# One wide denominator product per chunk, with the reciprocal of the whole tile on VectorE, in place of narrow denominators and a spreading product

## The chip, the cores and the metric

The kernel runs on one core of a Trainium2 chip. The metric is the device time of one execution in microseconds, lower is better.

## The reference

The computation is one transformer layer on 2048 tokens of width 128: attention and a mixture of experts side by side, both on the layer-normed input, added to the input. The change lies in the attention.

```
q, k, v = heads(xn @ Wq), heads(xn @ Wk), heads(xn @ Wv)      # 16 heads of 64
scores = einsum('bhqd,bhkd->bhqk', q, k) + rel_emb[buckets]   # bias by distance
attn = softmax(scores, axis=-1)
out = einsum('bhqk,bhkd->bhqd', attn, v).reshape(B, S, H * Dh) @ Wo
x = x + out + ffn(xn)
```

## The kernel before

Attention goes over 8 pairs of heads. The two heads of a pair stand in the two halves of the partitions. In a pair the queries go in 4 chunks of 512 (`QB`), and in a chunk the keys go in 16 tiles of 128, two to a block, so a chunk has 8 blocks, b = 0 to 7.

In each block TensorE writes, in this order: one tile of row maxima (`mb`, line 569, for a chunk ahead), the scores of two key tiles (`sc`, line 587, four float32r terms for two heads), a second tile of row maxima, then at most one task that uses the bank `pb`, and last the product of probabilities and values (`ob`, line 593) of the block before. `mb` is one buffer: before each tile of maxima TensorE waits until VectorE has reduced the last one (`mb_done`). VectorE goes through the same list in order: the reduction of the first `mb` tile (line 986 for a plain tile, lines 990 and 991 for one near the diagonal), the additions of the near bias to the scores (line 1026, in some blocks), the reduction of the second, and then what the `pb` task leaves to it. ScalarE takes the exponentials into a ring of 8 tiles `probs`, and GpSimd adds them up into `p_sum` (lines 503 and 506), whose sum over the partitions is the softmax denominator of each query.

Which `pb` task stands in which block is a table, `pb_tasks`: key, query and value projections for the next pair or chunk (KEY, QRY, VAL; `project_in` line 553, `values_in` line 562), the row of maxima (MROW, line 577), and the finish of the chunk before, whose tasks are DEN in block 3, SPREAD in block 4 and PROJ in block 6. A `pb` task waits until the one before has been read (`pb_done`). The last pair has SORTED tasks (line 688, 8 of them) in its free slots, from block 4 of chunk 1 on, in order: transposes of the sorted tokens for the experts.

- DEN (`denominators`, line 602): 16 products with one column of ones as the moving side, which leave the denominators in 8 columns of `pb`, queries on the partitions. VectorE takes the reciprocal of these 8 columns into `rden` (line 1070).
- SPREAD (`spread`, line 610): 8 products of `rden`, broadcast, with the identity, which put the reciprocals on all 64 rows of each head, queries along the columns. VectorE multiplies this 128x512 tile by the stored output `o_raw` (`normalise`, line 1032).
- PROJ (`project_out`, line 619): the product with Wo, added to `y` by VectorE (line 1037).

The DEN tasks number 31 in the loops (none in chunk 0 of the first pair). A 32nd, with its SPREAD and PROJ, stands behind the loops, in front of the experts. "The chunk of block 3" below is the chunk whose scores run at that time.

Of the kernel before, what the change touches and what calls it, by code (L numbers as in the profile page):

```python
# [11 lines left out]
P = 128  # L12
# [10 lines left out]
CH = S // QB  # L23
TC = QB // P
HALF = P // 2
# [24 lines left out]
CW = TILES + MT  # L50


KEY, QRY, VAL, DEN, SPREAD, PROJ, MROW, SORTED = range(8)


def near_window(c, kt):
# [70 lines left out]
def pb_tasks(first, last):  # L127

    out = {(c, b): None for c in range(CH) for b in range(BLOCKS)}
    for c in range(CH):  # L130
        if not last:
            for k, b in enumerate((1, 5)):
                out[c, b] = (KEY if c < 2 else VAL, 2 * (c % 2) + k)
        if not (last and c + 2 >= CH):
            out[c, 2] = (QRY, c + 2)
        if not (first and c == 0):
            out[c, 3] = (DEN, c - 1)
            out[c, 4] = (SPREAD, c - 1)
            out[c, 6] = (PROJ, c - 1)
        if not (last and c + 1 >= CH):  # L140
            out[c, 7] = (MROW, c + 1)
    if last:
        free = [q for q in out if out[q] is None and q > (1, 2)]
        for m in range(XG):
            out[free[m]] = (SORTED, m)
    return out
# [5 lines left out]

PB_ALL = sum(1 for v in pb_tasks(False, False).values() if v)

PB_SKIP = 3


def max_before(i, c, b):
# [14 lines left out]
def build(nc, x, wq, wk, wv, wo, rel_emb, router_w, w1, b1, w2, b2, consts, out):  # L173
    ctx = ExitStack()
    with ctx:
# [42 lines left out]
        wait_carrier = sb("wait_carrier", [P, 4])  # L218
        probs = [sb(f"probs{r}", [P, 2, QB]) for r in range(RING)]
        p_sum = [sb(f"p_sum{p}", [P, 2, QB]) for p in range(2)]  # L220
        rden = sb("rden", [P, 2 * TC])
        o_raw = sb("o_raw", [P, QB])
        o_norm = sb("o_norm", [P, QB])
        wo_sb = sb("wo_sb", [P, 2, D])
# [75 lines left out]
        probs_used = sem("probs_used")  # L300
        p_summed = sem("p_summed")
        o_stored = sem("o_stored")
        mb_ready = sem("mb_ready")
        mb_done = sem("mb_done")
        pb_ready = sem("pb_ready")
# [221 lines left out]
        def _(pe):  # L527
# [67 lines left out]
                mm.then_inc(probs_used, 1)  # L595

            def denominators(c):
                for h in range(2):
                    for t in range(TC):
                        for half in range(2):  # L600
                            at = t * P + half * HALF
                            mm = pe.matmul(pb[rows(half), h * TC + t:h * TC + t + 1], p_sum[c % 2][:, h, at:at + HALF],  # L602
                                           ones[:, 0:1], start=True, stop=True, tile_position=(0, half * HALF))
                return mm

            def spread():

                for t in range(TC):
                    for h in range(2):
                        mm = pe.matmul(pb[rows(h), t * P:(t + 1) * P],  # L610
                                       rden[:, h * TC + t:h * TC + t + 1].to_broadcast([P, HALF]), ident[:, :],
                                       start=True, stop=True, tile_position=(0, h * HALF))
                return mm

            def project_out(w):
# [36 lines left out]
            def pb_task(i, par, first, last, c, b):  # L652
                tasks = pb_tasks(first, last)
                if tasks[c, b] is None:
                    return
                kind, m = tasks[c, b]
                done = pb_count(tasks, c, b)
                if done or not first:

                    pe.wait_ge(pb_done, pb_before(i, first) + done)  # L660
                if kind == KEY:
                    if m == 0:

                        pe.wait_ge(w_in[1 - par], 24 * (i + (3 if par else 2)))
                    mm = project_in(pb, KEY, m, 1 - par)
                elif kind == QRY:
                    further, chunk = pair_of(m)
                    mm = project_in(pb, QRY, chunk, par if not further else 1 - par)
                elif kind == VAL:
                    mm = values_in(pb, m, wqkv[:, 1 - par, VAL, :])  # L670
                elif kind == DEN:

                    pe.wait_ge(p_summed, RING + UNITS * i + T * c)
                    mm = denominators(m % CH)
                elif kind == SPREAD:
                    mm = spread()
                elif kind == PROJ:
                    if m == 0:
                        pe.wait_ge(wo_in[par], 8 * (i + (1 if par else 2)))
                    mm = project_out(wo_sb[:, 1 - par if m < 0 else par, :])  # L680
                elif kind == MROW:
                    pe.wait_ge(mcol_done, CH * i + m + 1)
                    mm = maxima_row()
                else:
                    if m == 0:
                        pe.wait_ge(xs_in, 16)
                    for t in range(TC * m, min(TC * (m + 1), MT)):
                        mm = pe.transpose(pb[:, (t % TC) * P:(t % TC + 1) * P], xs[:, t, :], ident[:, :])
                mm.then_inc(pb_ready, 1)
# [51 lines left out]
            pe.wait_ge(p_summed, RING + UNITS * PAIRS)  # L741
            denominators(CH - 1).then_inc(pb_ready, 1)
            pe.wait_ge(pb_done, pb_before(PAIRS - 1, False) + LAST_PB + 1)
            spread().then_inc(pb_ready, 1)
            pe.wait_ge(pb_done, pb_before(PAIRS - 1, False) + LAST_PB + 2)
            project_out(wo_sb[:, 1, :]).then_inc(pb_ready, 1)
            pe.wait_ge(pb_done, pb_before(PAIRS - 1, False) + LAST_PB + 3)

            def hidden(u, n, count):
                pe.wait_ge(tile_in[u], count)  # L750
# [126 lines left out]
        def _(dve):  # L877
# [150 lines left out]

            def normalise(stored):

                dve.wait_ge(o_stored, stored)
                return dve.tensor_tensor(o_norm[:, :], pb[:, :], o_raw[:, :], ALU.mult)

            def add_projected(c):
# [4 lines left out]
            def pair(i, par, first, last):  # L1039
                maxes, pbt = max_tasks(last), pb_tasks(first, last)  # L1040
                highs = [0]

                def max_task(c, b, k):
                    if k >= len(maxes[c, b]):
                        return
                    ahead, n = maxes[c, b][k]
                    further, chunk = pair_of(c + ahead)
                    done = max_before(i, c, b) + k + 1
                    if near_block(*MAX_ORDER[chunk][n]) and (n == 0 or not near_block(*MAX_ORDER[chunk][n - 1])):
                        dve.wait_ge(emax_in, 32 * (i + further + 1))  # L1050
                    row_maxima(chunk, n, done)
                    if n == MAXES - 1:
                        chunk_maxima(i + further, chunk, done, CH * i + c + 2)

                for c in range(CH):
                    for b in range(BLOCKS):
                        max_task(c, b, 0)
                        for k in range(BLOCK):
                            near(i, c, BLOCK * b + k)
                        max_task(c, b, 1)  # L1060
                        if pbt[c, b]:
                            kind, m = pbt[c, b]
                            ready = pb_before(i, first) + pb_count(pbt, c, b) + 1
                            if kind in (KEY, QRY):
                                highs[0] += 1
                                dve.wait_ge(pb_high, HIGHS * i + highs[0])
                                low(pb, kind, m % CH, 1 - par).then_inc(pb_done, 1)
                            elif kind == DEN:
                                dve.wait_ge(pb_ready, ready)
                                dve.reciprocal(rden[:, :], pb[:, 0:2 * TC]).then_inc(pb_done, 1)  # L1070
                            elif kind == SPREAD:
                                dve.wait_ge(pb_ready, ready)
                                normalise(CH * i + c).then_inc(pb_done, 1)
                            elif kind == PROJ:
                                dve.wait_ge(pb_ready, ready)
                                add_projected(m % CH)
                            elif kind == SORTED:
                                n = min(TC * (m + 1), MT) - TC * m
                                dve.wait_ge(pb_ready, ready)
                                dve.tensor_copy(xsT[:, QB * m:QB * m + n * P], pb[:, 0:n * P]).then_inc(pb_done, 1)  # L1080

            pairs(dve, pair)
            dve.wait_ge(pb_ready, pb_before(PAIRS - 1, False) + LAST_PB + 1)
            dve.reciprocal(rden[:, :], pb[:, 0:2 * TC]).then_inc(pb_done, 1)
            dve.wait_ge(pb_ready, pb_before(PAIRS - 1, False) + LAST_PB + 2)
            normalise(CH * PAIRS).then_inc(pb_done, 1)
            dve.wait_ge(pb_ready, pb_before(PAIRS - 1, False) + LAST_PB + 3)
            add_projected(CH - 1)

            def expert_tile(u, n):  # L1090
# [7 lines left out]
            for n in range(MT // 4 * 4, MT):  # L1098
                expert_tile(n % 4, n)

            dve.wait_ge(pb_done, pb_before(PAIRS - 1, False) + LAST_PB + 3)
            for t in range(T):
                dve.wait_ge(gathered[t // TC], 16 * TC)
                dve.scalar_tensor_tensor(out=y[:, t, :], in0=xn[:, t, :], scalar=gate[:, t:t + 1], in1=y[:, t, :],
# [53 lines left out]
```

## Time and profile before

| | us |
|---|---|
| median of 3 runs (1538.38 to 1540.89) | 1540.3 |
| the profiled execution, its own time | 1537.89 |
| its span | 1536.0 |
| TensorE busy in it | 1443.2 |
| VectorE busy | 928.9 |
| GpSimd busy | 1176.3 |
| ScalarE busy | 684.2 |

The span is that of the instructions; the execution's own time has 1.9 us around it. A chunk takes some 42 us, a pair 167 us.

### The profile page before, as it was taken

To read this page: it belongs to the slowest core of one execution; us is meant where nothing else is said; L and a number is where in the kernel's file an instruction comes from. 1 tells how busy PE (TensorE), PEld (TensorE's weight loads), DVE (VectorE), ACT (ScalarE), POOL (GpSimd) and SP (SyncE) were. 2 spreads that over 40 slices of the span, in tenths; PEclk is the share of its full clock that TensorE was granted. 3 is DMA by queue.
4 is the path that set the end of the run, shared out by engine and by line. 5 is a ranking of instruction groups with operands and counts; after the bars stand their busy time and mean duration, and the time that the engine had idled before them with its cause. 6 is when DMAs were issued, how large, how long until landed. Compare 5 with 4: busy or idle time off the path is not lost.

```text
span 1536.0 us, 29788 instructions
## 1 busy us (share of the span) xinstructions
PE 1443.2 (94%) x10877; PEld 835.6 (54%) x10878; DVE 928.9 (60%) x1956; ACT 684.2 (45%) x1011; POOL 1176.3 (77%) x532
## 2 busy tenths in 40 slices
PE   6489999999999999999999999999999999998992
PEld 3245555555555555555555555555555555554781
DVE  4657666667567666776666656766677666760111
ACT  3044545444445444544455445544455445443330
POOL 0468888888988888888888898888888888888003
PEclk8689999999999999999999999999999999999555
DMA  6000010000000010001000000001000110010242
GB/s 159 27 1 6 1 53 1 3 6 32 22 3 6 2 52 3 8 1 53 1 3 6 32 23 3 7 1 53 1 3 1 53 51 1 1 29 1 82 123 70
DMA packets 40220, 37.85 MB, mean 25 GB/s; under 512 B 6961, under 2 KB 36017, under 8 KB 40050
## 3 DMA queue, kind: packets, MB, share of 16 engines
q1 hardware_dynamic: 39058, 33.87, 7.5%
q0 software_dynamic: 1024, 2.10, 0.5%
q8 instruction: 91, 1.49, 0.4%
q14 instruction: 47, 0.39, 0.1%
HBM read 29.91 MB, written 6.05 MB: 23 GB/s over the span
## 4 chain that ended last, share of the span: by engine, by line
PE 87%; DVE 6%; issue 4%; POOL 2%; DMA 1%; ACT 0%; SPq 0%; POOLq 0%; DVEq 0%; ACTq 0%
PE sc L587 29%; PE ob L593 27%; PE mb L569 11%; PE pb L553 4%; DVE mx L986 3%; PE pb L602 2%; PE pb L610 2%; PE pb L577 2%; PE pb L562 2%; PE sc L752 2%; PE pb L619 1%; PE ob L764 1%; PE pb L764 1%; POOL xs L515 1%; POOL p_sum L506 1%
## 5 line engine op out<-in xcount | busy, mean ns | idle before, releaser
L506 POOL TENSOR_TENSOR p_sum<-p_sum,probs 128x1024 f32<-128x1024 f32 x448 | 1066.1, 2380 | 127.9 <-ACT probs L828 66.7
L986 DVE TENSOR_REDUCE mx<-mb 128x2 f32<-128x1024 f32 x336 | 410.8, 1223 | 218.1 <-PE mb L569 218.1
L593 PE MATMUL ob<-probs,v_sb 128*64 128x512 f32 x2048 | 486.0, 596 | 0.0
L830 ACT ACTIVATE probs<-sc 128x1024 f32<-128x1024 f32 x256 | 248.7, 1023 | 357.8 <-PE sc L587 204.1
L991 DVE CUSTOM_DVE_ANT_0 mb<-mb,max_tables_sb 128x512 f32<-128x512 f32 x352 | 236.7, 710 | 158.1 <-issue 158.1
L827 ACT ACTIVATE probs<-sc,e_near 128x512 f32<-128x512 f32 x256 | 176.1, 688 | 298.3 <-PE sc L587 191.4
L569 PE MATMUL mb<-k_hi,q_hi 64*128 64x512 f32 x1024 | 238.9, 461 | 39.0 <-DVE mx L986 26.4
L569 PEld LDWEIGHTS mb<-k_hi,q_hi 64*128 64x128 f32 x1024 | 97.9, 187 | 270.2 <-issue 150.2
L593 PEld LDWEIGHTS ob<-probs,v_sb 128*64 128x64 f32 x2048 | 136.5, 137 | 193.4 <-issue 182.4
L587 PE MATMUL sc<-q_hi,k_hi 64*128 64x512 f32 x1024 | 203.9, 393 | 0.0
L587 PE MATMUL sc<-q_lo,k_hi 64*128 64x512 f32 x1024 | 203.3, 392 | 0.0
L587 PE MATMUL sc<-m_row,one_row 64*128 64x512 f32 x1024 | 203.0, 390 | 0.0
L587 PE MATMUL sc<-q_hi,k_lo 64*128 64x512 f32 x1024 | 202.9, 391 | 0.0
L828 ACT ACTIVATE probs<-sc,e_near 128x512 f32<-128x512 f32 x256 | 175.6, 686 | 0.0
L503 POOL TENSOR_TENSOR p_sum<-probs 128x1024 f32<-128x1024 f32 x32 | 76.6, 2394 | 87.4 <-ACT probs L828 87.4
L1026 DVE TENSOR_TENSOR sc<-sc,e_near 128x436 f32<-128x436 f32 (+2 forms) x176 | 109.4, 638 | 27.5 <-PE sc L587 24.4
L587 PEld LDWEIGHTS sc<-m_row,one_row 64*128 64x128 f32 x1024 | 97.6, 185 | 21.4
L587 PEld LDWEIGHTS sc<-q_hi,k_lo 64*128 64x128 f32 x1024 | 97.7, 185 | 21.2
L587 PEld LDWEIGHTS sc<-q_lo,k_hi 64*128 64x128 f32 x1024 | 97.4, 185 | 20.7
L587 PEld LDWEIGHTS sc<-q_hi,k_hi 64*128 64x128 f32 x1024 | 97.4, 186 | 18.7 <-issue 4.1
L515 POOL DMA_INDIRECT xs<-sorted_outputs,slot_u x16 | 15.1, 947 | 95.5 <-DMA sorted_outputs<-xs 90.9
L553 PE MATMUL pb<-wide,wqkv 128*64 128x512 f32 x232 | 62.6, 618 | 0.0
(117 smaller groups left out, 951.8 us busy)
## 6 DMA issues: line engine op xcount, KB each, us to landing
max_tables_sb<-bias_by_distance SPq DMA_DIRECT2D x16, 576.0 KB, 4.4
w_sb<-in_L_ffn_w SPq DMA_DIRECT2D x58, 128.0 KB, 2.1
e_near<-bias_by_distance SPq DMA_DIRECT2D x16, 384.0 KB, 4.3
sorted_tokens<-zeros SPq DMA_DIRECT2D x1, 1856.0 KB, 13.3
sorted_outputs<-xs SPq DMA_DIRECT2D x7, 256.0 KB, 2.4
out<-y SPq DMA_DIRECT2D x1, 1024.0 KB, 5.1
wqkv<-in_L_attn_Wk SPq DMA_DIRECT2D x8, 64.0 KB, 2.0
wqkv<-in_L_attn_Wq SPq DMA_DIRECT2D x8, 64.0 KB, 2.5
```

Source lines behind the costliest of these rows:

```text
L503: pool.tensor_tensor(s[:, :, :], ring(r - 1)[:, :, :], ring(r)[:, :, :], ALU.add).then_inc(p_summed, 2)
L506: pool.tensor_tensor(s[:, :, :], s[:, :, :], ring(r)[:, :, :], ALU.add).then_inc(p_summed, 1)
L553: mm = pe.matmul(bank[rows(h), :], wqkv[:, wpar, kind, rows(h)], tokens[:, c * QB:(c + 1) * QB], start=True, stop=True, tile_position=(0, ...
L569: mm = pe.matmul(mb[:, h, :], q_hi[rows(h), t * P:(t + 1) * P], k_hi[kpar][rows(h), (CH - 1 - b) * QB:(CH - b) * QB], start=True, stop=Tru ...
L587: mm = pe.matmul(sc[u % 2][:, h, :], k[rows(h), :], q[rows(h), :], start=(n == 0), stop=(n == len(terms) - 1), tile_position=(h * HALF, 0))
L593: mm = pe.matmul(ob[rows(h), :], v_sb[vpar][:, u, rows(h)], ring(T * c + u)[:, h, :], start=(u == 0), stop=(u == T - 1), tile_position=(0, ...
L827: act.activation(p[:, 0, :], s[:, 0, :], ACT.Exp, bias=near_right[0])
L828: act.activation(p[:, 1, :], s[:, 1, :], ACT.Exp, bias=near_right[1]).then_inc(exp_done, 1)
L830: act.activation(p[:, :, :], s[:, :, :], ACT.Exp).then_inc(exp_done, 1)
L986: dve.tensor_reduce(mx[c % 2][:, :, at, b], mb[:, :, :], AX.X, ALU.max).then_inc(mb_done, 1)
L991: r = dve.tensor_tensor_reduce(mb[:, h, :], mb[:, h, :], e_max[h][:, col:col + QB], 1.0, LOW, ALU.add, ALU.max, accum_out=mx[c % 2][:, h, ...
L1026: dve.tensor_tensor(s[:, :, a:b], s[:, :, a:b], e_near[:, :, version, col:col + b - a], ALU.add).then_inc(near_added, 1)
```

## The change

DEN becomes two products, one for each head, with a 64-column block of ones as the stationary side and all 512 columns of `p_sum` as the moving side: each denominator then stands on all 64 rows of its head. VectorE takes the reciprocal of the whole 128x512 tile, PSUM to PSUM in place, waits for it through a new semaphore `rden_done`, and multiplies at once by `o_raw`. SPREAD, its slot, `rden` and the narrow reciprocal are gone. The slots of the other tasks stay, except that the last pair's SORTED tasks also take the slots that SPREAD leaves.

```diff
-KEY, QRY, VAL, DEN, SPREAD, PROJ, MROW, SORTED = range(8)
+KEY, QRY, VAL, DEN, PROJ, MROW, SORTED = range(7)
...
             out[c, 3] = (DEN, c - 1)
-            out[c, 4] = (SPREAD, c - 1)
             out[c, 6] = (PROJ, c - 1)
...
-PB_SKIP = 3
+PB_SKIP = 2
...
             def denominators(c):
+
                 for h in range(2):
-                    for t in range(TC):
-                        for half in range(2):
-                            at = t * P + half * HALF
-                            mm = pe.matmul(pb[rows(half), h * TC + t:h * TC + t + 1], p_sum[c % 2][:, h, at:at + HALF],
-                                           ones[:, 0:1], start=True, stop=True, tile_position=(0, half * HALF))
-                return mm
-
-            def spread():
-
-                for t in range(TC):
-                    for h in range(2):
-                        mm = pe.matmul(pb[rows(h), t * P:(t + 1) * P],
-                                       rden[:, h * TC + t:h * TC + t + 1].to_broadcast([P, HALF]), ident[:, :],
-                                       start=True, stop=True, tile_position=(0, h * HALF))
+                    mm = pe.matmul(pb[rows(h), :], ones[:, 0:HALF], p_sum[c % 2][:, h, :], start=True, stop=True,
+                                   tile_position=(0, h * HALF))
                 return mm
...
             def normalise(stored):
 
+                dve.reciprocal(pb[:, :], pb[:, :]).then_inc(rden_done, 1)
                 dve.wait_ge(o_stored, stored)
+                dve.wait_ge(rden_done, stored)
                 return dve.tensor_tensor(o_norm[:, :], pb[:, :], o_raw[:, :], ALU.mult)
...
                             elif kind == DEN:
                                 dve.wait_ge(pb_ready, ready)
-                                dve.reciprocal(rden[:, :], pb[:, 0:2 * TC]).then_inc(pb_done, 1)
-                            elif kind == SPREAD:
-                                dve.wait_ge(pb_ready, ready)
                                 normalise(CH * i + c).then_inc(pb_done, 1)
...
             denominators(CH - 1).then_inc(pb_ready, 1)
             pe.wait_ge(pb_done, pb_before(PAIRS - 1, False) + LAST_PB + 1)
-            spread().then_inc(pb_ready, 1)
+            project_out(wo_sb[:, 1, :]).then_inc(pb_ready, 1)
             pe.wait_ge(pb_done, pb_before(PAIRS - 1, False) + LAST_PB + 2)
-            project_out(wo_sb[:, 1, :]).then_inc(pb_ready, 1)
-            pe.wait_ge(pb_done, pb_before(PAIRS - 1, False) + LAST_PB + 3)
```

VectorE, blocks 3 and 4 of chunk 0 in a pair of the loop, before: the second maxima reduction of block 3, its `pb` task, and block 4 to its task. What stands in brackets are the semaphores of a wait.

```order
L986 TENSOR_REDUCE mx<-mb 128x2 [waits mb_ready]
L1069 REGISTER_ALU
L1070 RECIPROCAL rden<-pb 128x8 [waits pb_ready]
L984 REGISTER_ALU
L986 TENSOR_REDUCE mx<-mb 128x2 [waits mb_ready]
L984 REGISTER_ALU
L986 TENSOR_REDUCE mx<-mb 128x2 [waits mb_ready]
L1072 REGISTER_ALU
L1032 TENSOR_TENSOR o_norm<-pb,o_raw 128x512 [waits o_stored,pb_ready]
```

And now:

```order
L970 TENSOR_REDUCE mx<-mb 128x2 [waits mb_ready]
L1055 ISA
L1015 RECIPROCAL pb<-pb 128x512 [waits pb_ready]
L1018 TENSOR_TENSOR o_norm<-pb,o_raw 128x512 [waits rden_done,o_stored]
L968 REGISTER_ALU
L970 TENSOR_REDUCE mx<-mb 128x2 [waits mb_ready]
L968 REGISTER_ALU
L970 TENSOR_REDUCE mx<-mb 128x2 [waits mb_ready]
```

The first maxima reduction of block 4 now stands behind a reciprocal of 512 columns and a multiplication; the multiplication has left the end of block 4. The changed file is shorter above these lines, so L970 here is L986 there.

TensorE, blocks 3 and 4 of chunk 0 in a pair of the loop, from the second maxima tile of block 3 (the first `mb` row) to the first of block 5 (the last), before:

```order
L569 MATMUL mb<-k_hi,q_hi 128x512 x2
L660 REGISTER_ALU
L673 REGISTER_ALU
L602 MATMUL pb<-ones,p_sum 64x1 x16
L593 MATMUL ob<-probs,v_sb 64x512 x4
...
L569 MATMUL mb<-k_hi,q_hi 128x512 x2
L610 MATMUL pb<-ident,rden 64x128 x8
L593 MATMUL ob<-probs,v_sb 64x512 x4
L702 REGISTER_ALU
L569 MATMUL mb<-k_hi,q_hi 128x512 x2
```

And now:

```order
L568 MATMUL mb<-k_hi,q_hi 128x512 x2
L661 REGISTER_ALU
L599 MATMUL pb<-p_sum,ones 64x512 x2
L592 MATMUL ob<-probs,v_sb 64x512 x4
...
L568 MATMUL mb<-k_hi,q_hi 128x512 x2
L592 MATMUL ob<-probs,v_sb 64x512 x4
L688 REGISTER_ALU
L568 MATMUL mb<-k_hi,q_hi 128x512 x2
```

The second maxima tile of block 4 is followed by the values product at once; DEN is two products (x2) where it was 16.

## Rows read from the trace of the kernel before

**Rows 1.** The page, its first part: busy us, share, instructions.

```profile
PE 1443.2 (94%) x10877; PEld 835.6 (54%) x10878; DVE 928.9 (60%) x1956; ACT 684.2 (45%) x1011; POOL 1176.3 (77%) x532
```

**Rows 2.** Chain of waits, chunk 0 of a middle pair: start, us, what.

```profile
602.43 1.03 PE pb L602 x32
603.46 1.77 PE ob L593 x8
...
607.76 1.02 PE pb L610 x16
608.79 1.72 PE ob L593 x8
...
613.00 1.01 PE pb L553 x4
```

**Rows 3.** Chain of waits, blocks 7 and 0, the same pair.

```profile
622.77 1.23 DVE mx L986
624.04 0.50 PE mb L569 x2
...
629.81 1.87 PE ob L593 x8
```

**Rows 4.** VectorE's groups by form: count, busy us, mean ns, idle before.

```profile
L1026 DVE TENSOR_TENSOR sc<-sc,e_near 128x692 f32<-128x692 f32 x64 | 56.4, 882 | 5.5 <-PE sc L587 2.4
...
L1026 DVE TENSOR_TENSOR sc<-sc,e_near 128x180 f32<-128x180 f32 x48 | 16.8, 349 | 17.1 <-PE sc L587 17.1
L1070 DVE RECIPROCAL rden<-pb 128x8 f32<-128x8 f32 x31 | 6.1, 198 | 4.7 <-PE pb L602 4.7
...
L909 DVE RECIPROCAL gate<-total 128x16 f32<-128x16 f32 x1 | 0.3, 253 | 0.0
```

**Rows 5.** Timeline, VectorE, chunk 0: start, us, instruction, idle before it.

```profile
603.62 0.20 DVE L1070 RECIPROCAL rden<-pb 128x8 f32<-128x8 f32 x1
605.71 1.23 DVE L986 TENSOR_REDUCE mx<-mb 128x2 f32<-128x1024 f32 x1 [1.90 <-PE mb L569]
...
608.95 0.68 DVE L1032 TENSOR_TENSOR o_norm<-pb,o_raw 128x512 f32<-128x512 f32 x1
```

**Rows 6.** Timeline, VectorE, chunks 1, 2 and 3 of the same pair.

```profile
645.84 0.20 DVE L1070 RECIPROCAL rden<-pb 128x8 f32<-128x8 f32 x1
647.91 1.23 DVE L986 TENSOR_REDUCE mx<-mb 128x2 f32<-128x1024 f32 x1 [1.87 <-PE mb L569]
650.57 1.22 DVE L986 TENSOR_REDUCE mx<-mb 128x2 f32<-128x1024 f32 x1
...
688.28 0.20 DVE L1070 RECIPROCAL rden<-pb 128x8 f32<-128x8 f32 x1
...
729.26 0.20 DVE L1070 RECIPROCAL rden<-pb 128x8 f32<-128x8 f32 x1
```

**Rows 7.** Chain of waits, SPREAD in chunks 1, 2 and 3.

```profile
649.96 1.02 PE pb L610 x16
...
691.93 1.02 PE pb L610 x16
...
733.39 1.02 PE pb L610 x16
```

**Rows 8.** Chain of waits, a SORTED task of the last pair.

```profile
1362.78 0.59 PE pb L688 x4
```

**Rows 9.** Timeline, GpSimd, the last chunk of the last pair.

```profile
1383.04 34.18 POOL L506 TENSOR_TENSOR p_sum<-p_sum,probs 128x1024 f32<-128x1024 f32 x14 [0.96 <-ACT probs L830]
```

**Rows 10.** Chain of waits, the 32nd denominators, behind the loops.

```profile
1417.36 1.89 PE pb L602 x32
...
1419.28 0.22 DVE rden L1084
...
1421.56 0.70 DVE o_norm L1032
```

**Rows 11.** Windows: stretch, its us, busy us of PE, PEld, DVE, ACT, POOL, granted clock.

```profile
1412.00:1417.00 5.00, 0.40 (x2) 0.00 (x0) 0.00 (x0) 0.60 (x1) 4.84 (x3) 0.95 0.00 0
```

More of the change, by code:

```diff
@@ L220, in build @@
         p_sum = [sb(f"p_sum{p}", [P, 2, QB]) for p in range(2)]
-        rden = sb("rden", [P, 2 * TC])
         o_raw = sb("o_raw", [P, QB])
@@ L302, in build @@
         o_stored = sem("o_stored")
+        rden_done = sem("rden_done")
         mb_ready = sem("mb_ready")
@@ L674, in pb_task @@
                     mm = denominators(m % CH)
-                elif kind == SPREAD:
-                    mm = spread()
                 elif kind == PROJ:
@@ L1069, in pair @@
                                 dve.wait_ge(pb_ready, ready)
-                                dve.reciprocal(rden[:, :], pb[:, 0:2 * TC]).then_inc(pb_done, 1)
-                            elif kind == SPREAD:
-                                dve.wait_ge(pb_ready, ready)
                                 normalise(CH * i + c).then_inc(pb_done, 1)
@@ L1083, in _ @@
             dve.wait_ge(pb_ready, pb_before(PAIRS - 1, False) + LAST_PB + 1)
-            dve.reciprocal(rden[:, :], pb[:, 0:2 * TC]).then_inc(pb_done, 1)
+            normalise(CH * PAIRS).then_inc(pb_done, 1)
             dve.wait_ge(pb_ready, pb_before(PAIRS - 1, False) + LAST_PB + 2)
-            normalise(CH * PAIRS).then_inc(pb_done, 1)
-            dve.wait_ge(pb_ready, pb_before(PAIRS - 1, False) + LAST_PB + 3)
             add_projected(CH - 1)
@@ L1099, in _ @@
                 expert_tile(n % 4, n)
-            dve.wait_ge(pb_done, pb_before(PAIRS - 1, False) + LAST_PB + 3)
+            dve.wait_ge(pb_done, pb_before(PAIRS - 1, False) + LAST_PB + 2)
             for t in range(T):
```

## The prediction

> **What bounds the kernel now.** The page first: TensorE is busy for 94% of the span, GpSimd for 77%, VectorE for 60% [rows 1]. The chain of waits next: in a middle chunk it is an unbroken run of TensorE pieces, each `pb` task between scores and values [rows 2]. So what leaves TensorE's list is worth its own length, and what makes TensorE wait costs in full. Where it waits for VectorE the chain shows the form of it: a maxima reduction of 1.23 us ends at 624.00, and the next `mb` tile starts 0.04 us later and takes 0.50 until the next piece [rows 3]. Third the timeline of VectorE around DEN: after the narrow reciprocal it is idle for 1.90 us, then reduces the first maxima tile of block 4 [rows 5]. TensorE needs that reduction for its second tile. This is the slack into which the wide reciprocal must fit.
>
> All sums below are against the profiled execution's own 1537.9 us, 2.4 us under the median of the runs.
>
> **TensorE.** DEN, 16 products with one column, takes 1.03 us and the values behind it 1.77. The wide form has the shape of a key projection, 64 stationary columns and 512 moving ones, two products, which takes 1.01, and values behind such a task take 1.72 [rows 2]. That is 0.07 us less for each DEN. SPREAD takes 1.02 and its values 1.72 [rows 2]. In a block without a task the values take 1.87 [rows 3], so the empty slot saves 1.02 + 1.72 - 1.87 = 0.87. Together 0.94 us for each chunk.
>
> Of the 31 in the loops the last counts for nothing: from 1383.0 on GpSimd adds 14 tiles without a break, in 34.18 us [rows 9], and TensorE waits for it at the end. So 30 x 0.94 = **28.2 us less**.
>
> SORTED tasks move up: they take block 4 of chunks 1 and 2, so seven instead of five stand before the last chunk, in which GpSimd hides them. Two of 0.59 us [rows 8] come onto the path: **1.2 us more**.
>
> **The reciprocal.** A reciprocal of 8 columns takes 198 ns, one of 16 takes 253 [rows 4]. The difference gives 55 / 8 = 6.9 ns for a column and 143 ns around them. For an ordinary VectorE operation, in place in PSUM like this one, 180 columns take 349 ns and 692 take 882: 1.04 ns a column and 162 around [rows 4]. So the reciprocal is some six times slower for each column. I take 0.143 + 512 x 0.00688 = **3.66 us**.
>
> No row has a long one, so the bounds are these. From below: the 8-column row over the ordinary 162 ns, (198 - 162) / 8 = 4.5 ns, gives 2.47 us. From above: eight ordinary column times, 8.3 ns, which with the 16-column row leaves 120 ns around, gives 4.38 us. I take the value between, as it alone goes through both reciprocal rows. The 8 columns are read from PSUM and the 16 from SBUF, and this difference is where the slope could be off.
>
> The Trainium skill, VectorE: DVE Perf Modes, section "Walkthrough: the 8-slice pipeline in each mode", says that the reciprocal runs a divide step with a repeat count of 8. This speaks against a wide reciprocal; taken as eight column times it would be the upper bound, and the slope of the rows is a little below it.
>
> **What waits for it.** On VectorE the wide reciprocal starts where the narrow one does. The multiplication behind it takes 0.68 us [rows 5], and the new wait costs some 0.02, as between two VectorE steps elsewhere; I put in 0.69 for both, since neighbours overlap a little. Queued behind are the first maxima reduction of block 4, 1.23 us, and then the near additions. `mb` is one buffer, so TensorE's second tile waits: end of the reduction + 0.04 + 0.50, as in [rows 3]. The next TensorE piece in block 4, which was SPREAD, then starts at: start of the reciprocal + 3.66 + 0.69 + 1.77 = start + 6.12.
>
> - Chunk 0: 603.62 + 6.12 = 609.74 against 607.76 [rows 2, 5]: 1.98 us late.
> - Chunk 1: 645.84 + 6.12 = 651.96 against 649.96 [rows 6, 7]: 2.00.
> - Chunk 2: 688.28 + 6.12 = 694.40 against 691.93: 2.47. VectorE starts later here, behind a near addition.
> - Chunk 3: 729.26 + 6.12 = 735.38 against 733.39: 1.99.
>
> The 30 are 7, 8, 8 and 7 of these: 13.9 + 16.0 + 19.8 + 13.9 = 63.6 us. In chunk 1 two near additions stand between the two reductions, and with SPREAD gone the second is late too. The first reduction moves from 647.91 to 645.84 + 4.35 = 650.19, by 2.28, so the second ends at 650.57 + 2.28 + 1.22 = 654.07 [rows 6]. TensorE's values end at 651.96 + 1.87 = 653.83. With 0.54 and 0.43 for the `mb` tile after a wait and without one, that is 0.35 more, seven times (the last pair has a SORTED task there): 2.5 us. Sum of the waits: **66.0 us more**.
>
> The exponentials of blocks 4 and 5 come later by the same amount and bind nothing else. GpSimd needs 2.4 us a tile and the chunk grows, so its load falls. The last chunk of the last pair has no maxima, so its reciprocal is free.
>
> **The tail.** From the start of the last DEN to its multiplication now: 1421.56 - 1417.36 = 4.20 us, at half clock, and the reciprocal in it took 0.22 [rows 10]. Then: DEN 2.02 (twice the 1.01 above), 3.66, and some 0.04 of waits, 5.72: **1.5 us more**.
>
> **Sum:** 1537.9 - 28.2 + 1.2 + 66.0 + 1.5 = 1578.4; with the median of the runs a little above the profiled execution I say **1579 us**. In other words: the change takes 0.94 us from each chunk's TensorE list and puts a wait of 2.1 into it. A reciprocal of 2.35 us would be the break-even (40.5 / 31 = 1.31 below the 3.66), and below about 1.7 nothing would wait in chunks 0, 1 and 3.
>
> **Rivals.**
>
> 1. *The reciprocal runs at the ordinary rate* (the case on the other side). Then it takes 0.162 + 512 x 0.00104 = 0.69 us, and start + 0.69 + 0.69 + 1.77 lies before the next piece in all four chunks: 606.77 against 607.76 in chunk 0. VectorE hides everything. The tail gets 1.5 shorter. 1537.9 - 28.2 + 1.2 - 1.5 = 1509. For it: only two short forms were measured, one from each memory, and a fixed cost could explain part. Against it: ordinary operations differ by 8 ns between 8 and 16 columns, not by 55. Chance 0.08.
>
> 2. *Eight column times, 4.38 us.* Everything as in the forecast, with 0.72 us more at 31 places: 1579 + 22 = 1601. For it: the rule named above, and a slope of 6.9 that could be too low if the reading from PSUM costs more around it. Chance 0.20.
>
> 3. *The low end, 2.47 us*: 1.19 less at 31 places: 1579 - 37 = 1542, a tie. It needs the 8-column row to be right and the 16-column row to be wrong. Chance 0.06, as at other values below 2.6.
>
> 4. *The clock falls in the new gaps.* If TensorE ran at 1.2 GHz for the 4.3 us of work of one block behind each gap, 30 x 4.3 = 129 us would come on top, 1708. Against it: in a stretch of 5 us in which TensorE was busy for 0.40, the granted clock was 0.95 in the mean [rows 11], so it stood at the upper level, 2.4 GHz, through most of a gap twice as long as the new ones. Chance 0.02.
>
> That the change doesn't do what it says is excluded by the lists above: SPREAD is gone, DEN is two products. The forecast, a reciprocal between 3.0 and 4.1 us, has 0.64.
>
> **How the numbers follow.** The forecast's own range is 1558 to 1593 (3.0 and 4.1 us at 31 places). To hold 8 in 10 it must reach rival 2, so up to 1603, and I take the low end at 1552, which leaves out rivals 1, 3 and 4. No change can be told from a difference under about 0.2%, 3 us. Faster is rival 1 and a little of rival 3: 0.10. Same is the middle of rival 3: 0.03. Slower is the rest: 0.87.
>
> **What would show it.** Right: a group of wide reciprocals with a mean of 3.0 to 4.1 us, x32; no group for `rden` or SPREAD; the wide DEN at 1.01 us in the chain; in block 4 the chain passing from TensorE over the reciprocal, the multiplication and the maxima reduction back to TensorE, with gaps of some 2.0 us, 2.5 in chunk 2; TensorE's idle time up by about 65 us and the granted clock as before. Wrong: a reciprocal under 1 us and a chain that stays on TensorE (rival 1); a clock under 1.0 in blocks 4 and 5 (rival 4); or the right reciprocal with smaller gaps, which would mean that there is slack in VectorE's list that I have not counted.

## The result and the profile after

The changed kernel takes 1577.14 us (median of 4 runs, 1576.24 to 1577.49) against 1539.34 us for the kernel before (1536.0 to 1540.89). The ratio is 1.024, with an interval from 1.023 to 1.026: slower by 38 us. The forecast was 1579. Every run below has its own repeats of the kernel before beside it, with medians from 1537.6 to 1539.0 us. One of the six executions of before_held (experiment 4) took 3681 us, more than twice as long as the others; its ratio leaves it out, and without it the median stands 0.1 us lower. The profiled execution of the changed kernel took 1577.44 us, against 1537.89 before. Its page, first part:

```profile
PE 1430.6 (91%) x9469; PEld 787.7 (50%) x9470; DVE 1016.9 (65%) x1956; ACT 684.3 (43%) x1011; POOL 1175.8 (75%) x532
```

Against [rows 1] TensorE is busy for 12.6 us less in a span that is 39.6 us longer: the span grew by waits. TensorE's idle time is up by 52.2 us, where the prediction had about 65. VectorE is busy for 88 us more. The wide reciprocal is the reason (groups by form, as in [rows 4]):

```profile
L1015 DVE RECIPROCAL pb<-pb 128x512 f32<-128x512 f32 x32 | 107.4, 3357 | 20.9 <-PE pb L599 20.9
```

The chain of waits in chunk 0 of the same pair as in [rows 2], from the scores of block 3 (first row) to the values product of block 4 (last row):

```profile
613.36 1.84 PE sc L586 x16
615.19 0.24 PE mb L568 x2
...
616.60 3.37 DVE pb L1015
...
620.67 1.23 DVE mx L970
621.90 0.04 issue
621.94 0.50 PE mb L568 x2
622.44 1.87 PE ob L592 x8
```

The reader sees the step that was foretold. The chain leaves TensorE, runs over the reciprocal and the maxima reduction of block 4, and comes back 0.04 us after it. The reciprocal starts at 616.60 and the next TensorE piece at 622.44: 5.84 us, where the forecast had 6.12 with a reciprocal of 3.66 (5.82 with the measured 3.36). TensorE's timeline has the gap itself in brackets, for chunk 0 and for chunk 2:

```profile
621.94 0.50 PE L568 MATMUL mb<-k_hi,q_hi 64*128 64x512 f32 x2 [1.52 <-DVE mx L970]
...
707.67 0.51 PE L568 MATMUL mb<-k_hi,q_hi 64*128 64x512 f32 x2 [2.02 <-DVE mx L970]
```

The prediction expected gaps of 2.0 and 2.5 us. Each is 0.5 us shorter: 0.3 is the shorter reciprocal, and the rest is that the `mb` tile behind the gap takes 0.50 us and not 0.24, which belongs to the lateness but not to the gap.

One thing was not foretold. In chunk 2 the same piece of the chain goes on like this:

```profile
702.41 3.28 DVE pb L1015
...
706.40 1.23 DVE mx L970
...
707.67 0.51 PE mb L568 x2
708.17 3.08 PE ob L592 x8
711.26 0.72 PE mb L568 x2
```

The values take 3.08 us, not 1.87. The windows of TensorE (stretch, its length, TensorE's busy us, granted clock, DMA) say why. These are 5 us behind the gap of chunk 2, one row for each pair:

```profile
192.00:197.00 5.00, 5.00 (x20) 0.66 0.00 0
363.00:368.00 5.00, 4.72 (x16) 0.66 0.00 0
535.00:540.00 5.00, 4.97 (x32) 1.00 0.01 2
708.00:713.00 5.00, 5.00 (x22) 0.66 0.00 0
879.00:884.00 5.00, 4.63 (x16) 0.66 0.00 2
1053.00:1058.00 5.00, 5.00 (x24) 0.66 0.00 0
1224.00:1229.00 5.00, 4.83 (x18) 0.66 0.01 2
1394.00:1399.00 5.00, 4.82 (x16) 0.66 0.00 2
```

In seven of eight pairs the granted clock fell to the lower level, 1.2 GHz, for 3.4 us: 5 x 0.66 = 3.3, which is 1.6 at full and 3.4 at half. TensorE had stood still for 1.9 to 2.0 us before it, while the gaps of the other chunks are 1.5 or 1.6 us.

To see where the time went, take the start of the scores of every block (line 587, now 586) in both timelines and sum the differences by block, over all chunks up to the last one of the last pair:

| place | after less before, us | forecast |
|---|---|---|
| block 3, DEN | -2.2 | -2.1 |
| blocks 4 and 5 | +44.9 | +41.1 (-26.1 + 1.2 + 66.0) |
| block 7 | -4.2 | 0 |
| other blocks | +0.2 | 0 |
| the last DEN, its reciprocal, until the multiplication | +1.3 | +1.5 |

The sum is 40.0, the spans differ by 39.6.

### The profile page after: what moved, and what is told of

The parts are those of the page before. It is cut to its first block, busy times and chain, and to the rows that moved or that the text cites. A ratio compares the mean times of both kernels' runs of the same rounds, so it can differ in the third digit from the quotient of the medians.

```text
span 1575.6 us, 26918 instructions
## 1 busy us (share of the span) xinstructions
PE 1430.6 (91%) x9469; PEld 787.7 (50%) x9470; DVE 1016.9 (65%) x1956; ACT 684.3 (43%) x1011; POOL 1175.8 (75%) x532
## 4 chain that ended last, share of the span: by engine, by line
PE 70%; DVE 17%; issue 7%; POOL 3%; ACT 1%; DMA 1%; DVEq 0%; SPq 0%; POOLq 0%; ACTq 0%
PE sc L586 23%; PE ob L592 22%; PE mb L568 10%; DVE mx L970 7%; DVE pb L1015 7%; PE pb L552 3%; PE pb L576 2%; PE pb L561 2%; POOL p_sum L505 2%; PE sc L736 2%; PE pb L607 1%; DVE sc L1010 1%; PE ob L748 1%; PE pb L748 1%; POOL xs L514 1%
## 5 line engine op out<-in xcount | busy, mean ns | idle before, releaser
L970 DVE TENSOR_REDUCE mx<-mb 128x2 f32<-128x1024 f32 x336 | 410.5, 1222 | 166.5 <-PE mb L568 166.5
L592 PE MATMUL ob<-probs,v_sb 128*64 128x512 f32 x2048 | 495.2, 605 | 0.0
L1015 DVE RECIPROCAL pb<-pb 128x512 f32<-128x512 f32 x32 | 107.4, 3357 | 20.9 <-PE pb L599 20.9
```

Source lines behind the costliest of these rows:

```text
L592: mm = pe.matmul(ob[rows(h), :], v_sb[vpar][:, u, rows(h)], ring(T * c + u)[:, h, :], start=(u == 0), stop=(u == T - 1), tile_position=(0, ...
L970: dve.tensor_reduce(mx[c % 2][:, :, at, b], mb[:, :, :], AX.X, ALU.max).then_inc(mb_done, 1)
L1015: dve.reciprocal(pb[:, :], pb[:, :]).then_inc(rden_done, 1)
```

## The experiments

The theory (A): TensorE's list did get 28 us shorter, and the wide reciprocal, which stands in front of the maxima reduction of block 4, costs what it exceeds the slack by. Beside it (K): the gap in chunk 2 lets the clock fall. The rivals stand in each expectation.

### 1. TensorE's part alone, and shorter reciprocals

```diff
-                dve.reciprocal(pb[:, :], pb[:, :]).then_inc(rden_done, 1)
+                dve.reciprocal(pb[:, 0:8], pb[:, 0:8]).then_inc(rden_done, 1)
```

with 8, 256 or 384 columns.

> The changed kernel with the reciprocal cut to the first 8 of the 512 columns of the tile (the other columns are multiplied without it, so this part of the normalisation is left out). It keeps the wide DEN and the empty slot. Theory A (the whole loss is the time of the wide reciprocal, and TensorE's list did get 0.94 us a chunk shorter): no gap in block 4, 28 us under the kernel before, 1508 to 1512 us, TensorE idle in the loops as before (13 us). Rival B (the empty slot or the wide DEN brings nothing, because TensorE then waits for something else): within 5 us of the kernel before, 1535 to 1540.

> The changed kernel with the reciprocal on 256 of the 512 columns (the rest is multiplied without it). The 512 columns took 3.356 us; with 143 ns around them 256 should take 1.75. Theory A (start of the reciprocal + its time + 0.69 + 1.77 against the next TensorE piece): 0.1 us late in chunks 0, 1 and 3, 0.6 in chunk 2, so nearly all of the 28 us stays: 1515 to 1520 us and no fall of the clock. Rival C (the loss goes with the length of the reciprocal and has no slack ahead of it): half way between 1510 and 1577, 1543.

> The changed kernel with the reciprocal on 384 of the 512 columns (the rest is multiplied without it): 2.55 us. Theory A: 0.8 us less at 31 places than the full one and no fall of the clock, since the gap in chunk 2 is 1.2 us: 1577 - 25 - 11 = 1541, 1539 to 1545. Rival C (loss in proportion to the columns, from 1510 at 8): 1560.

Measured: 1521.4 us with 8 columns (ratio to the kernel before 0.9895, 0.987 to 0.992), 1524.6 with 256 (0.990, 0.988 to 0.992), 1545.7 with 384 (1.006, 1.004 to 1.007). The groups of the last two:

```profile
L1015 DVE RECIPROCAL pb<-pb 128x256 f32<-128x256 f32 x32 | 56.2, 1756 | 20.9 <-PE pb L599 20.9
```

```profile
L1015 DVE RECIPROCAL pb<-pb 128x384 f32<-128x384 f32 x32 | 81.8, 2557 | 20.9 <-PE pb L599 20.9
```

From 256 to 512 columns the reciprocal takes 1601 ns more, 6.25 ns a column, with 155 around. By the whole times 256 columns cost 3 us over 8, and the next 256 cost 53. But all three runs missed A's ranges on the slow side, w8 by 9 us, w256 by 5 and w384 by 1, and w8 spoke for neither side. Block by block against the kernel before, up to the last chunk, w8 gains 24.9 us in block 4 and 2.3 in block 3, as the sum said, and **loses 11.8 in block 7**, where nothing was changed. In the trace of w8 one operation had grown (group by form; before, the same group had a mean of 861 ns; in the changed kernel 650):

```profile
L983 DVE SCALAR_TENSOR_TENSOR mx_all<-right_side,max_tables_sb,mx 128x16 f32<-128x16 f32 x64 | 65.0, 1055 | 1.1
```

Block 7 moves by itself: it stands at +11.8 us with 8 columns, +2.3 with 256, +1.4 with 384 and -4.2 with 512, so the whole times mix two effects. Blocks 4 and 5 alone stand at -24.5, -14.3, +9.6 and +44.9. From 8 to 256 columns they lose 10.2 us, of 46 that the reciprocal grew at 30 places. The next 128 columns cost 23.9, and the last 128 cost 24.1 once the 11.2 us of the clock (experiment 2) are taken off; 128 columns at 6.25 ns and 30 places are 24.0. So Rival C falls: up to some 200 columns (an estimate from these steps) the reciprocal is hidden, and beyond that it costs its own length. At 256 columns chunk 2 already waits by 0.7 us and the others by 0.2 to 0.3.

### 2. The clock

```diff
-            def normalise(stored):
-
-                dve.reciprocal(pb[:, :], pb[:, :]).then_inc(rden_done, 1)
+            def normalise(stored, chunk=0):
+
+                dve.reciprocal(pb[:, 0:448 if chunk == 2 else QB], pb[:, 0:448 if chunk == 2 else QB]).then_inc(rden_done, 1)
...
-                                normalise(CH * i + c).then_inc(pb_done, 1)
+                                normalise(CH * i + c, c).then_inc(pb_done, 1)
```

> The changed kernel with the reciprocal on 448 columns in chunk 2 alone (64 columns there are multiplied without it), 0.40 us less. Theory K (the gap of 2.03 us in chunk 2, and it alone, lets TensorE's clock fall to half for 3.4 us, in 7 of 8 pairs, at some 1.5 us each): the gap becomes 1.6 as in the other chunks, the falls go, and the time falls by 3.2 + 11 = 14 us, to 1561 to 1565. Rival W (the clock falls for another reason, or its fall is hidden): 8 x 0.4 = 3.2 us less, 1573 to 1575, and the stretches at half clock stay.

Measured: 1569.8 us (ratio 1.020, 1.018 to 1.022), between the two. The windows behind the gap of chunk 2, of which three of eight stand here; the others read 1.00 too:

```profile
363.00:368.00 5.00, 5.00 (x42) 1.00 0.00 0
...
534.00:539.00 5.00, 5.00 (x44) 1.00 0.01 2
...
876.00:881.00 5.00, 4.87 (x32) 1.00 0.00 2
```

The clock no longer falls. Blocks 4 and 5 of chunk 2 add 8.5 us to the kernel before, where they added 22.9: 14.4 less. Of these 8 x 0.40 = 3.2 are the shorter reciprocal, and 11.2 the seven falls, 1.6 us each. That is K's number. It does not reach the total, as block 7 of chunk 2 takes back 6.1 us, the same effect as in w8.

The other way round, a longer gap in chunk 0:

```diff
                                 normalise(CH * i + c).then_inc(pb_done, 1)
+                                if c == 0:
+                                    dve.reciprocal(spare[:, 0:80], o_raw[:, 0:80])
```

> The changed kernel with 80 more columns of reciprocal (SBUF to a tile that nothing reads) behind the multiplication in chunk 0 alone, 0.6 us more. Theory K (a gap of about 2 us is enough for the clock to fall): the gap in chunk 0 grows from 1.5 to 2.1 us, and the clock now falls in chunk 0 too in most of 7 pairs: 7 x 0.6 + 7 x 1.5 = 15 us more, 1588 to 1594. Rival W (the fall has to do with something else in chunk 2, its near additions or maxima near the diagonal): 4 us more, 1580 to 1583, and no stretch at half clock behind chunk 0.

Measured: 1582.1 us (1.028, 1.027 to 1.030), under K's range and at the upper part of W's. The clock does fall behind chunk 0 now, in four pairs, one of which is

```profile
279.00:284.00 5.00, 4.93 (x18) 0.66 0.00 0
```

but behind chunk 2 only in three: seven in all as before, where 15 places had a gap of 2.0 us. So W is wrong about the place: chunk 2 is nothing special. K is wrong about the number: a gap of this length is not always followed by a fall. What decides among them stays open. In after_held (below) one fall even stood behind a gap of 1.55 us, in chunk 1 of the last pair.

### 3. VectorE's part alone

```diff
                                 dve.reciprocal(rden[:, :], pb[:, 0:2 * TC]).then_inc(pb_done, 1)
+                                dve.wait_ge(o_stored, CH * i + c)
+                                dve.reciprocal(spare[:, :], o_raw[:, :])
```

> The kernel before, with one reciprocal more: 512 columns from SBUF to SBUF (o_raw to a tile that nothing reads) right behind the narrow one in the 31 chunks of the loops. Nothing on TensorE is changed. Theory A (the wait comes from VectorE's list alone): start + 0.1 + 3.36 + 1.77 is 1.1 us late in chunks 0, 1 and 3 and 1.6 in chunk 2, 37 us in all: 1570 to 1577, no fall of the clock as no gap reaches 2 us. Rival D (a reciprocal in place in PSUM is slow because of PSUM, and one in SBUF takes some 0.7 us): no change, 1537 to 1541.

Measured: 1568.4 us (1.020, 1.018 to 1.022). The chain of waits in chunk 0 has the same form as in the changed kernel, with SPREAD (line 611) behind it:

```profile
613.53 1.94 DVE spare L1073
615.47 1.19 issue
616.67 1.18 DVE mx L987
617.84 0.04 issue
617.88 0.50 PE mb L570 x2
618.39 1.02 PE pb L611 x16
```

From SBUF the 512 columns take 3.30 us, so PSUM is not the reason, and D falls. Block 4 grows by 31.5 us where 37 were worked out (0.92 in chunk 0, 1.39 in chunk 2): each wait was put some 0.1 to 0.2 us too high. The time is 2 us under A's range, and it shows that VectorE's list alone is enough for such a loss.

### 4. The accident in block 7

`mx_all` is two small VectorE operations a chunk, whose operands all lie in SBUF. Here they are in the kernel before, both in one row, and GpSimd's addition beside them (timeline of chunk 0, in the pair of [rows 2]):

```profile
619.48 2.37 POOL L506 TENSOR_TENSOR p_sum<-p_sum,probs 128x1024 f32<-128x1024 f32 x1 [1.30 <-ACT probs L828]
```

```profile
620.09 1.94 DVE L999 SCALAR_TENSOR_TENSOR mx_all<-right_side,max_tables_sb,mx 128x16 f32<-128x16 f32 x2
```

GpSimd's addition ends at 621.85, and the pair's first operation, which began at 620.09, ends 0.03 us later; the second takes 0.22. This holds of all 31 long ones: each ends 0.03 or 0.04 us behind an addition. How long they are is a matter of when they come, and that moves with everything else. The Trainium skill, SBUF — State Buffer, section "Terms", says that VectorE and GpSimd share a port pair, that it is held for a full instruction and that "the loser **fully blocks**"; GPSIMD Engine Reference, section "1. Specifications", names VectorE instructions with two SBUF inputs among those that it contends with. These rows agree. The test takes one of the inputs from PSUM:

```diff
-                dve.wait_ge(mb_done, done)
+                dve.wait_ge(mb_done, done - 1)
+                dve.wait_ge(mx_last, chunks)
+                held = mb[:, 0, 0:2 * TC * CH].rearrange("p (h t b) -> p h t b", h=2, t=TC)
+                dve.tensor_copy(held, mx[c % 2][:, :, :, :]).then_inc(biased, 1)
+                dve.wait_ge(biased, chunks)
...
-                                                 scalar=max_right[h], in1=mx[c % 2][:, h, :, :],
+                                                 scalar=max_right[h], in1=held[:, h, :, :],
...
-                r.then_inc(biased, 1)
-                dve.wait_ge(biased, chunks)
+                r.then_inc(mb_done, 1)
+                dve.wait_ge(mb_done, done)
```

`mx_last` is signalled by the last reduction of a chunk in place of `mb_done`, which now follows the second operation.

> The kernel before with one thing changed: the two small VectorE operations that put the chunk's maxima together (mx_all, three SBUF operands, 32 of 64 of them stretched from 0.23 us to as much as 2.4) read the maxima from a copy in the bank mb instead of from SBUF, and mb is given back behind them. Computes everything. Theory G (with two inputs in SBUF they wait until GpSimd's running addition ends): all 64 take about 0.2 us, the excess of block 7 (1.06 us in chunk 0, 0.77 in chunk 1) goes for the most part, and 10 to 16 us are saved: 1522 to 1528. Rival H (they are slow for another reason, or the excess is the near additions' own): 1536 to 1542.

> The changed kernel with the same move of mx_all's inputs. Theory G: block 7 of chunk 0 loses its excess of 1.1 us, chunk 1 has none to lose here, the gaps and falls of the clock of block 4 stay: 8 to 11 us under the changed kernel, 1566 to 1570, so that the difference to before_held is the change without the accident of GpSimd's phase: 38 to 46 us by the sum with 3.36 us for the reciprocal (31) and seven falls of the clock (11). Rival H: no difference, 1575 to 1579.

> The reciprocal on 8 columns (the others are multiplied without it) and the same move of mx_all's inputs. Theory G: the 11.8 us that block 7 gained against the kernel before go, and with them the excess that was there before: 1494 to 1500, which is 28 us under before_held, as the first part of the sum says. Rival H (block 7 is late for want of VectorE time, and the empty slot is therefore worth only 17 us): 1517 to 1523.

Measured: before_held 1526.3 us (0.991, 0.989 to 0.993), after_held 1566.2 (1.018, 1.016 to 1.020), w8_held 1495.7 (0.973, 0.971 to 0.975). In before_held the group is

```profile
L1006 DVE SCALAR_TENSOR_TENSOR mx_all<-right_side,max_tables_sb,mb 128x16 f32<-128x16 f32 x64 | 11.9, 228 | 1.1
```

and has the same mean, 228 ns, in the other two, although 62 of the 64 still run beside an addition of GpSimd. Theory G holds in all three. Block 7 stands 15 to 16 us under the kernel before in each, so the accident is gone, and the two parts of the sum can be read bare. TensorE's part: w8_held less before_held is -30.6 us, against -28.9 (forecast -28.2 + 1.2, and 1.9 less at the end). In before_held's trace block 1 of the very first chunk is 2.6 us longer than in w8_held's, for a reason that stays open, which may account for the 1.7 us between them. The whole change: after_held less before_held is +39.9 us, where the sum had 42, with eight falls of the clock in the one and none in the other. The executions of after_held lie between 1559.9 and 1570.3 us, so this difference is known to some 5 us.

### 5. A reciprocal that fits

```diff
+            PIECES = {0: (368, 72, 72), 1: (368, 0, 144), 2: (300, 64, 148), 3: (368, 72, 72)}
...
+                        if b == 4 and pbt[c, 3]:
+                            invert(c, 1)
                         for k in range(BLOCK):
                             near(i, c, BLOCK * b + k)
                         max_task(c, b, 1)
+                        if b == 4 and pbt[c, 3]:
+                            invert(c, 2)
+                            normalise(CH * i + c).then_inc(pb_done, 1)
...
-                                normalise(CH * i + c).then_inc(pb_done, 1)
+                                invert(c, 0)
```

`invert(c, n)` takes the reciprocal of piece n. In split2 the middle piece is empty and the last one has its columns.

> Computes all that the changed kernel does. The wide reciprocal is cut in two: 368 columns (300 in chunk 2) behind DEN, the rest and the multiplication at the end of block 4, where SPREAD's multiplication stood; SORTED tasks stay out of block 4. Theory A (only what exceeds the slack of a block is lost): no gap in block 4 (0.35 at most in chunk 1), at the start of block 5 none in chunk 0, up to 0.8 in chunks 1 and 2, 0.4 in chunk 3: 8 to 14 us under the kernel before, 1526 to 1532. Rival E (VectorE has no free time in these blocks, so what leaves one wait comes back in the next): 1560 or more.

> As split2, but the second part is cut again: 72 columns (64 in chunk 2, none in chunk 1) between the first maxima reduction of block 4 and what follows, where VectorE is idle for 0.6 to 0.9 us. Theory A: the gap of chunk 3 goes and that of chunk 2 halves: 4 to 6 us under split2, 1521 to 1527. Rival F (each piece has 0.14 us around it, which eats the gain): as split2 within 2 us.

> split3 with the same move. Computes everything. Theory G: the 7.2 us that block 7 had gained and its older excess go: 1510 to 1518, the fastest of all that compute everything, 9 to 14 us under before_held. Rival H: 1532 to 1536.

Measured: split2 1538.5 us (1.0003, 0.9994 to 1.0012), split3 1534.15 (0.998, 0.997 to 0.999), split3_held 1514.7 (0.985, 0.983 to 0.986).

split2 missed its range by 6 us. Block 4 gains 23.7 us and loses nothing to gaps, but block 5 loses 21.7 (0.3, 0.8, 1.1 and 0.6 us in chunks 0 to 3) where the expectation allowed at most 16 (0, 0.8, 0.8 and 0.4): VectorE's work at the end of block 4 makes the next maxima late. The middle piece is worth what was expected, though split3 with it misses its range by 7 us: it is 4.3 us faster than split2, its block 5 loses 13.3, and F falls. What split3 lacks is in block 7 again, 7.2 us, and goes with it in split3_held, the fastest of all that compute everything: 23 us under the kernel before and 11.6 under before_held. So of these 23 us a half comes from moving one input of `mx_all`, and a half from the change with its reciprocal in pieces. Its chain in blocks 3 to 5 of chunk 0 stays on TensorE:

```profile
595.86 0.23 PE mb L569 x2
596.09 1.01 PE pb L600 x4
597.10 1.72 PE ob L593 x8
...
601.09 0.26 PE mb L569 x2
601.35 1.87 PE ob L593 x8
603.22 0.43 PE mb L569 x2
```

So the idea of the change is sound. Its fault is where its reciprocal stands.

## Why the prediction was right, and where not

- *TensorE's list, -28.2 us*: shown. Block 3 gave -2.2 (-2.1), the empty slot -24.9 in w8 with the two SORTED tasks in it (-26.1 + 1.2 = -24.9). The changed kernel's own page has TensorE busy for only 12.6 us less, as work at half clock and the longer `mb` tiles behind a wait count as busy; w8's has 1415.5 us, 27.7 less.
- *The reciprocal, 3.66 us*: too long. It took 3.36, inside the bounds. The slope between 8 and 16 columns, 6.9 ns, was the error; from 256 to 512 columns it is 6.25. At 31 places this is 9 us.
- *What waits for it*: shown, from both sides (before_recip, w8). The places, the order of the chunks and the form of the chain are as said. With 3.36 in its place the sum of the waits is 57 us. Measured are 44.9 + 26.1 - 1.2 = 69.8 in blocks 4 and 5, less 11.2 for the clock: 58.6.
- *The clock*: the step that failed, "the granted clock as before". Rival 4 had 2 in 100, on the ground that in [rows 11] the clock stood at the upper level through most of a gap twice as long. That row did not carry the conclusion: it has the clock during a gap and not behind it, and the piece that followed, the last DEN, took 1.89 us in place of 1.03 [rows 2, 10], so the clock had fallen by then. In the changed kernel the fall came, though behind one chunk in four and for 1.6 us, not 4.3 behind each: 11.2 us in all.
- *Block 7, -4.2 us*: the second failure, as it was not in the sum at all. The group of `mx_all` stood in the trace with a mean of 861 ns for 16 columns. An operation four times as long as its neighbours of that size was a sign that I passed over.
- *The tail*: 1.3 us against 1.5.

So 1579 against 1577 is closer than its parts deserve, and this closeness is luck. Too long a reciprocal (+9) and the missing fall of the clock (-11) nearly cancel, and block 7 (+4) more than makes up for the 1.6 us that the other waits lacked. Rival 2, eight column times, is answered as well: 6.25 ns against 1.04 for an ordinary operation is six of them, and the measurement decides.

## What to carry to other kernels

Before moving work from a busy engine to one that has time on average, find the one place where it will stand, and what is queued behind it there; here the step from 8 to 256 columns of reciprocal cost 10 us in the blocks where it stands and the next 256 cost 59, the clock included, and cut in pieces most of the 512 fitted. Price an operation by its own slope, and measure that slope on a length near the one to be used. When a kernel's time shifts in a place that was not touched, look for an operation whose mean is far above others of its size: it may wait for something that its row does not name, as `mx_all` did.

## What was not expected of the hardware

- A reciprocal on VectorE takes 6.25 ns a column of fp32 and 0.155 us around, from PSUM in place; 512 columns from SBUF to SBUF take 3.30 us against 3.36.
- A gap of 2.0 us in a TensorE that is otherwise busy was followed, in 7 of 8 cases, by 3.4 us at a granted clock of 0.5, at a cost of 1.6 us; in c0_long in 7 of 15. Gaps of 1.5 or 1.6 us were not, but for one in after_held. What decides is not shown.
- A VectorE operation of this kernel with two inputs in SBUF waits until GpSimd's running addition ends, and then takes up to 2.4 us in place of 0.23; with one of the inputs from PSUM none of 64 waited. The profile shows this as a longer operation, not as a wait. In this kernel the move was worth 11 us.
